# Decoder of two layers: cross-attention with gathered heads by transposition, the V product ahead of the output product, first masks ahead of the scores, and the norm's last step on GpSimd

## The chip, the core and the metric

The kernel runs on one core of a Trainium2 chip. The metric is the device time of one execution in microseconds (us), less is better. The core has five engines that run on their own and meet at semaphores: TensorE (PE in the profile, its weight loads PEld), VectorE (DVE), ScalarE (ACT), GpSimd (POOL) and SyncE (SP), which here issues DMAs. TensorE writes to PSUM, eight banks of 512 float32 columns by 128 partitions, called bank 0 to 7 below.

## The reference

Two decoder layers over x of 16 sequences, 128 tokens by 128 channels, in float32. Each layer has a mixer, a cross-attention to a context of 120 tokens, and a feed-forward part, and each part ends with a residual sum and a LayerNorm over the channels. The mixer of layer 0 is a selective scan, that of layer 1 a retention; the feed-forward parts are a soft mixture of experts and a two-matrix network. The change touches the two cross-attentions alone:

```python
q = _split_heads(query @ Wq + bq)            # 16 heads of 8 channels
k = _split_heads(key_ @ Wk + bk)
v = _split_heads(value @ Wv + bv)
score = jnp.einsum('bhqd,bhkd->bhqk', q, k) / jnp.sqrt(jnp.float32(dh))
score = jnp.where(mask == 0, jnp.float32(-1000000000.0), score)   # layer 0 only
attn = jax.nn.softmax(score, axis=-1)
out = jnp.einsum('bhqk,bhkd->bhqd', attn, v)
...
x = _layernorm(x + out @ Wo + bo, axis=-1)
```

Layer 1 does the same without a mask.

## The kernel before

All 16 sequences ("tiles" t = 0 to 15) stay in the SBUF tensor X. Each cross-attention is a pipeline of steps that is written once for each engine, as `step(j, par)` with t = 2j + par; `attention(lay, ln0)` builds it for layer `lay`, and u = 16 lay + t numbers the tiles of both layers. Steps -2 to 1 and the last four are written out, the ones between run in a hardware loop of two steps. Every engine works through its own step in the order of the code, so the order in the code is the order in time on that engine, and a wait holds all that stands behind it.

In step t, tiles t-1 to t+3 are in flight. The pieces, with the lines of the profile:

- TensorE: scores of tile t+1 (L1602, four matmuls into banks 2 to 5, each for four heads), in layer 0 the mask added to each of the four banks by a bf16 matmul (L1608); transposes of x and context of tile t+2 (L1637, L1638); the gather of tile t-1's heads into bank 1 (L1645, four matmuls by the selection matrix `sel9`); transposes of tile t's probabilities, quarters 0 and 1 (L1623); q, k and v of tile t+2 (L1652 to L1654); the transpose of tile t-1's normalised heads `on` (L1657); quarters 2 and 3 (L1623); the output product of tile t-1 with Wo (L1663); the V product of tile t (L1671, 16 small matmuls into bank 6).
- VectorE: for tile t+1, in two halves of eight heads, the maximum over each row of scores (L1154) and the subtraction (L1156); between the halves, for tile t-1, the reciprocal of the softmax sums (L1170) and the division (L1174), which gives `on`; in layer 0 the mask of tile t+2 (L1140 to L1145: a 0/1 flag, the flag times a large negative number, a minimum, a scale); the last step of tile t-2's LayerNorm (L1015, `ln_norm`); tile t-1's residual sum out of bank 1 (L996) and its moments (L1003, L1008); the copy of v of tile t+2 (L1189).
- ScalarE: the copy of x and context transposed (L813); quarters 0 and 1 out of PSUM (L804); the exponential of tile t+1's first half (L796 in layer 0, L798 in layer 1); q and k with their biases (L824, L825); the copy `oT` of the transposed `on` (L830); quarters 2 and 3 (L804); the second exponential; the copy `poT` of the V product (L840).
- GpSimd: the copy xs of x (L463), x plus output bias (L477, xr), k expanded by head for the scores (L482, kexp), then the rstd of tile t-1 (L407 adds epsilon, L409 takes the power -0.5, in `ln_rstd`).

The waits that the prediction follows: the residual sum on VectorE waits for the output product (semaphore a_out); the output product waits for `oT` (a_otc), which waits for the transpose of `on` (a_ot); the V product waits for quarters 2 and 3 (a_ptc); the first exponential waits for the first subtraction (a_sub); the maxima wait for the scores (a_s). GpSimd's k expansion waits for k (a_qk), and the scores wait for it (a_kexp). After each cross-attention, the last steps are interleaved by hand with the first pieces of the feed-forward part, which on TensorE begin with a transpose of X (L1686) in layer 0 and with `up(g, par)` (L1901, L1907) in layer 1.

## Time and profile before

| | us |
|---|---|
| median of 3 runs | 1039.52 (1038.76 to 1044.23) |
| profiled execution | 1039.93 |
| its span, first to last instruction | 1038.1 |
| PE busy | 860.9 (83%) |
| DVE busy | 777.2 (75%) |
| POOL busy | 557.2 (54%) |
| ACT busy | 497.2 (48%) |

The shares are means over stages with different limits. The cross-attention of layer 0 lies between about 254 and 397 us, that of layer 1 between about 855 and 1003 us of the span; the granted TensorE clock has a mean of 0.896 of full speed over the whole span.

### The profile page before, as it was taken

The numbers are of one execution on the slowest core, as the hardware profiler recorded it, in microseconds if no ns is written. First come the engines' busy times: TensorE is split into PE (matmuls) and PEld (weight loads), VectorE is DVE, ScalarE is ACT, GpSimd is POOL, SyncE is SP. The second block draws the span as 40 slices with busy tenths as digits, with TensorE's granted clock in tenths as the row PEclk, the third lists the DMA queues.
The fourth block names the chain that finished last, engine by engine and source line by source line (L and its number), as shares of the span: only waits on it lengthen the run. The fifth ranks groups of instructions, "written<-read, shape, count | busy, mean of one in ns | idle before, by whom it ended". The sixth has DMA issues, their size and how long they took to land.

```text
span 1038.1 us, 16005 instructions
## 1 busy us (share of the span) xinstructions
PE 860.9 (83%) x5450; PEld 516.7 (50%) x5458; DVE 777.2 (75%) x1174; ACT 497.2 (48%) x890; POOL 557.2 (54%) x456
## 2 busy tenths in 40 slices
PE   6949798988799986888888677998868858999775
PEld 3314343333566762223233237998546646777554
DVE  3756889988899965899999845996548874788623
ACT  3756676753676663454455522121212324677641
POOL 0345988973233322899999964775234522233222
PEclk9968999999999996788889878999868968899899
DMA  4200000000000000000000041101000000000001
GB/s 124 66 1 1 1 0 1 0 1 5 18 15 17 14 2 0 1 0 1 0 0 1 1 122 42 50 0 31 2 0 0 2 5 6 8 9 7 2 5 36
DMA packets 23326, 15.49 MB, mean 15 GB/s; under 512 B 9209, under 2 KB 19678, under 8 KB 23150
## 3 DMA queue, kind: packets, MB, share of 16 engines
q1 hardware_dynamic: 22846, 14.35, 5.2%
q8 instruction: 27, 0.44, 0.2%
q10 hardware_dynamic: 432, 0.53, 0.2%
q14 instruction: 21, 0.17, 0.1%
HBM read 13.81 MB, written 1.05 MB: 14 GB/s over the span
## 4 chain that ended last, share of the span: by engine, by line
PE 36%; DVE 23%; issue 17%; POOL 16%; ACT 5%; DMA 1%; DVEq 0%; POOLq 0%; ACTq 0%; another core or an unknown queue 0%; SPq 0%
POOL slots L502 4%; PE bank L1529 4%; POOL spare L515 3%; PE bank L1602 3%; DVE arena L1085 3%; PE bank L1793 3%; PE bank L1671 3%; POOL arena L507 2%; DVE arena L1154 2%; DVE spare L1085 2%; DVE slotsT L1085 2%; DVE arena L1156 2%; POOL spare L519 2%; PE bank L1785 2%; POOL slots L554 2%
## 5 line engine op out<-in xcount | busy, mean ns | idle before, releaser
L407 POOL TENSOR_SCALAR lnve<-lnmv 128x1 f32<-128x1 f32 (+1 forms) x72 | 21.3, 296 | 153.0 <-DVE lnmv L1008 153.0
L482 POOL TENSOR_TENSOR arena<-arena,hm 128x480 f32<-128x480 f32 x32 | 31.6, 986 | 132.2 <-ACT arena L825 132.2
L1154 DVE TENSOR_REDUCE arena<-bank 128x8 f32<-128x960 f32 x64 | 73.7, 1152 | 25.0 <-PE bank L1602 20.0
L432 POOL TENSOR_TENSOR arena<-slots,arena 128x2048 f32<-128x2048 f32 x16 | 72.1, 4526 | 36.4 <-ACT slots L754 23.6
L702 ACT ACTIVATE bank<-arena 128x508 f32<-128x508 f32 (+1 forms) x128 | 83.1, 685 | 9.0 <-DVE slotsT L1085 3.6
L804 ACT COPY arena<-bank 120x512 f32<-120x512 f32 x128 | 69.9, 606 | 31.6 <-PE bank L1623 31.1
L1715 PE MATMUL bank<-slots,X 128*128 128x512 f32 x128 | 73.6, 728 | 12.2 <-POOL slots L502 12.2
L1690 PE MATMUL bank<-phiT,xT 128*128 128x512 f32 x128 | 81.5, 723 | 0.7 <-DVE slots L1230 0.7
L1085 DVE TENSOR_TENSOR_SCAN arena<-bank,arena 128x1024 f32<-128x1024 f32 x32 | 71.7, 2272 | 12.9 <-ACT bank L702 10.6
L507 POOL TENSOR_TENSOR arena<-slotsT,mxp 128x2048 f32<-128x2048 f32 x16 | 72.4, 4525 | 12.7 <-DVE mxp L1219 12.7
L1156 DVE TENSOR_TENSOR arena<-bank,arena 128x960 f32<-128x960 f32 x64 | 74.1, 1158 | 2.2
L1623 PE MATMUL bank<-ident,arena 128*120 128x128 f32 x512 | 70.5, 282 | 0.4 <-ACT arena L804 0.4
L1529 PE MATMUL bank<-arena,ident 128*128 128x512 f32 x128 | 66.2, 642 | 1.6 <-DVE arena L1085 1.4
L1015 DVE TENSOR_SCALAR X<-lny,lnmv,lnrs 128x128 f32<-128x128 f32 (+1 forms) x80 | 54.1, 689 | 14.3 <-POOL lnrs L409 14.0
L502 POOL TENSOR_TENSOR slots<-slots,rD 128x2048 f32<-128x2048 f32 x16 | 58.2, 3637 | 12.0 <-DVE rD L1238 12.0
L1793 PE MATMUL bank<-phiT,slotsT 128*128 128x128 f32 x512 | 61.1, 279 | 0.0
L1623 PEld LDWEIGHTS bank<-ident,arena 128*120 128x120 f32 x512 | 59.7, 146 | 1.6 <-issue 0.8
L1793 PEld LDWEIGHTS bank<-phiT,slotsT 128*128 128x128 f32 x512 | 59.8, 196 | 0.0
L754 ACT COPY slots<-bank 128x512 f32<-128x512 f32 x56 | 32.8, 586 | 50.3 <-PE bank L1519 33.8
L1211 DVE TENSOR_REDUCE sm<-bank 128x32 f32<-128x1024 f32 x32 | 38.6, 1205 | 20.4 <-ACT slotsT L866 10.3
L1715 PEld LDWEIGHTS bank<-slots,X 128*128 128x128 f32 x128 | 28.7, 237 | 49.6 <-issue 34.7
L908 ACT COPY slotsT<-bank 128x512 f32<-128x512 f32 x32 | 17.3, 589 | 74.4 <-PE bank L1785 74.4
(260 smaller groups left out, 2148.4 us busy)
## 6 DMA issues: line engine op xcount, KB each, us to landing
rC<-in_ctx SPq DMA_DIRECT2D x32, 60.0 KB, 1.8
arena<-in_x SPq DMA_DIRECT2D x4, 256.0 KB, 2.8
arena<-in_c_decay SPq DMA_DIRECT2D x1, 1024.0 KB, 4.9
out<-X SPq DMA_DIRECT2D x4, 256.0 KB, 2.3
rC<-in_mask_Bx1xSxS_ik SPq DMA_DIRECT2D x16, 60.0 KB, 1.8
arena<-in_L_attn_W_in ACTq DMA_DIRECT2D x1, 256.0 KB, 3.5
arena<-in_L_attn_conv_w ACTq DMA_DIRECT2D x1, 256.0 KB, 4.4
arena<-in_L_ffn_W_fc SPq DMA_DIRECT2D x1, 256.0 KB, 2.9
```

Source lines behind the costliest of these rows:

```text
L432: pool.tensor_tensor(hb[(2 * q + c) % 4].rearrange("p (s n) -> p s n", s=4), Bb[:, q % 2, :].rearrange("p (s n) -> p s n", s=4), mid(dtx_a ...
L502: pool.tensor_tensor(v, v, bc(rD[:, t % 2, :].unsqueeze(2), PS), ALU.mult).then_inc(e_Dn, 1)
L507: pool.tensor_tensor(EC[:, t, :].rearrange("p (n s) -> p n s", s=PS), lgc[:, t % 2, :].rearrange("p (n s) -> p n s", s=PS), mid(mxp[:, t % ...
L702: ins = A(bank[:, 2 * hf + i, :].rearrange("p (j n) -> p j n", j=GT)[:, :, 1:P], dt_all[:, c, ds(GW * g, GW)].rearrange("p (j n) -> p j n" ...
L1085: dve.tensor_tensor_scan(h, bank[:, 2 * hf:2 * hf + 2, :].rearrange("p b n -> p (b n)"), h, 0.0, ALU.mult, ALU.add).then_inc(m_h, 1)
L1154: RED(m.rearrange("p b h n -> p b (h n)"), s, AX.X, ALU.max).then_inc(a_max, 1)
L1156: TT(sc[:, par, 8 * hf:8 * hf + 8, :].rearrange("p (b h) n -> p b h n", b=2), s, m.to_broadcast([P, 2, 4, SK]), ALU.subtract).then_inc(a_s ...
L1529: ins = MM(bank[:, 4 + c, :], I, hb[(2 * q + c) % 4][:, GW * n:GW * n + GW], start=False, stop=(q == 3 and n == 3))
L1623: ins = pe.transpose(bank[0:SK, 6 + r % 2, P * i:P * i + P], sc[:, par, 4 * r + i, :], I)
L1690: MM(bank[:, to, :], xT[:, t % 2, 0:P], phiT[:, 512 * i:512 * i + 512], start=True, stop=False)
L1715: ins = MM(bank[:, ACC[b], :], X[:, t, :], slots[:, t % 2, 512 * b:512 * b + 512], start=(t == 0), stop=(t == NT - 1), skip_group_check=True)
L1793: ins = MM(bank[:, 4 + par, 0:D], slotsT[:, par, c, :], Yt[:, c, :], start=(c == 0), stop=(c == EC_N - 1))
```

## The change

Five edits, all in the two cross-attentions.

1. Gather by transposition: the four matmuls by `sel9` (36 columns out) become four transposes (128 columns out) that fill all of bank 1, and VectorE reads heads there at a stride of 32 columns.
2. V product ahead of the output product, on TensorE. The transpose of `on` and the output product move behind it, to the end of the step; quarters 2 and 3 then follow q, k and v directly. On ScalarE quarters 2 and 3 come ahead of `oT`, and `poT` ahead of the second exponential.
3. First masks ahead (layer 0): the masks of banks 2 and 3 are written by `first_masks`, a step early, between the transpose of `on` and the output product, and the scores are added on top; the first half of the scores is then announced right after its matmuls, and the masks of banks 4 and 5 follow.
4. The mask on VectorE takes three instructions where it took four, the flag and its product in one.
5. The LayerNorm's last step on GpSimd: `ln_one` takes the place of `ln_rstd` and VectorE's `ln_norm`: mean subtracted, rstd, product, two new operations of 128 by 128. VectorE's residual sum gets a wait on x_ready of two tiles earlier.

The core of the diff:

```diff
+            def ln_one(e, par, t):
+
+                pool.wait_ge(lnmv_s, e + 1)
+                pool.tensor_scalar(lnve[:, par, 0:1], lnmv[:, par, 0:1, 1], LN_EPS, None, ALU.add).then_inc(lnve_s, 1)
+                y = lny[:, par, 0, :]
+                pool.tensor_tensor(y, y, lnmv[:, par, 0, 0:1].to_broadcast([P, D]), ALU.subtract)
+                pool.wait_ge(lnve_s, e + 1)
+                pool.tensor_tensor(lnrs[:, par, 0:1], lnve[:, par, 0:1], mhalf[:, 0:1], ALU.pow).then_inc(lnrs_s, 1)
+                pool.wait_ge(lnrs_s, e + 1)
+                pool.tensor_tensor(tile(X, t), y, lnrs[:, par, 0:1].to_broadcast([P, D]), ALU.mult).then_inc(x_ready, 1)
...
-                    TS(mflag[:, par, :], maskb[:, par, :], 0.0, None, ALU.is_equal).then_inc(a_flag, 1)
-                    dve.wait_ge(a_flag, 2 * t + 1)
-                    TS(mbias[:, par, :], mflag[:, par, :], MASKED, None, ALU.mult).then_inc(a_mb, 1)
+                    TS(mbias[:, par, :], maskb[:, par, :], 0.0, MASKED, ALU.is_equal, ALU.mult).then_inc(a_mb, 1)
...
-                    if ok(t - 2):
-                        ln_norm(ln0 + t - 2, par, t - 2, 1)
                     if ok(t - 1):
                         dve.wait_ge(a_out, u)
                         dve.wait_ge(a_xr, u)
+                        if not (num(t) and t < 3):
+                            dve.wait_ge(x_ready, ln0 + t - 2)
...
+                def first_masks(u, par):
+
+                    pe.wait_ge(a_mb, u + 1)
+                    if not (num(u) and u == 0):
+                        pe.wait_ge(a_sub, 2 * u - 1)
+                    for b in (0, 1):
+                        MM(bank[:, 2 + b, 0:4 * SK].rearrange("p (h n) -> p h n", h=4), identb[:, :], mid(mbias[:, par, :], 4), start=True, stop=False, skip_group_check=True)
...
-                            ins = MM(bank[:, 1, 36 * r:36 * r + 36], poT[:, 1 - par, r, :], sel9[:, :], start=True, stop=True)
+                            ins = pe.transpose(bank[:, 1, P * r:P * r + P], poT[:, 1 - par, r, :], I)
...
+                    if ok(t - 1):
+                        pe.wait_ge(a_on, u)
+                        pe.transpose(bank[:, 1, 0:D], on[:, 1 - par, :], I).then_inc(a_ot, 1)
+                    if lay == 0 and ok(t + 2):
+                        first_masks(u + 2, par)
+                    if ok(t - 1):
+                        pe.wait_ge(a_otc, u)
+                        MM(bank[:, 1, 0:D], oT[:, 1 - par, :], wo, start=True, stop=True).then_inc(a_out, 1)
```

How the orders change. TensorE, one step of layer 1 (written out, behind the loop), before:

```order
L1602 MATMUL bank<-arena 128x480 x4
L1637 MATMUL bank<-ident,xs 128x128
L1638 MATMUL bank<-ident,rC 128x120
L1645 MATMUL bank<-sel,arena 128x36 x4
L1623 MATMUL bank<-ident,arena 120x128 x8
L1652 MATMUL bank<-xT,wa 128x128
L1653 MATMUL bank<-xT,wa 128x120
L1654 MATMUL bank<-wa,xT 120x128
L1657 MATMUL bank<-ident,arena 128x128
L1623 MATMUL bank<-ident,arena 120x128 x8
L1663 MATMUL bank<-wa,arena 128x128
L1671 MATMUL bank<-arena 32x128 x16
```

and the same step now, where L1660 is the gather, L1679 the V product, L1684 the transpose of `on` and L1689 the output product:

```order
L1611 MATMUL bank<-arena 128x480 x4
L1652 MATMUL bank<-ident,xs 128x128
L1653 MATMUL bank<-ident,rC 128x120
L1660 MATMUL bank<-ident,arena 128x128 x4
L1638 MATMUL bank<-ident,arena 120x128 x8
L1667 MATMUL bank<-xT,wa 128x128
L1668 MATMUL bank<-xT,wa 128x120
L1669 MATMUL bank<-wa,xT 120x128
L1638 MATMUL bank<-ident,arena 120x128 x8
L1679 MATMUL bank<-arena 32x128 x16
L1684 MATMUL bank<-ident,arena 128x128
L1689 MATMUL bank<-wa,arena 128x128
```

The transpose of `on` and the output product stand behind the V product now, next to each other, with only the copy `oT` of ScalarE between them. In layer 0 two mask matmuls lie between the two as well.

ScalarE, one step of layer 1, before (L804 is a quarter, L798 an exponential, L830 `oT`, L840 `poT`):

```order
L813 COPY xT<-bank 128x248
L804 COPY arena<-bank 120x512 x2
L798 ACTIVATE arena<-arena 128x960
L824 ACTIVATE arena<-bank,ab 128x128
L825 ACTIVATE arena<-bank,ab 128x120
L830 COPY arena<-bank 128x128
L804 COPY arena<-bank 120x512 x2
L798 ACTIVATE arena<-arena 128x960
L840 COPY arena<-bank 128x512
```

and now, with L816 the quarters, L810 the exponentials, L845 `oT` and L850 `poT`:

```order
L825 COPY xT<-bank 128x248
L816 COPY arena<-bank 120x512 x2
L810 ACTIVATE arena<-arena 128x960
L836 ACTIVATE arena<-bank,ab 128x128
L837 ACTIVATE arena<-bank,ab 128x120
L816 COPY arena<-bank 120x512 x2
L845 COPY arena<-bank 128x128
L850 COPY arena<-bank 128x512
L810 ACTIVATE arena<-arena 128x960
```

`oT` moved behind quarters 2 and 3; the first exponential, q and k still stand ahead of these.

VectorE, one step of layer 0 now (L1165 maximum, L1167 subtraction, L1152 to L1156 the mask, L1008 the residual sum, L1200 the copy of v):

```order
L1165 TENSOR_REDUCE arena<-bank 128x8
L1167 TENSOR_TENSOR arena<-bank,arena 128x960
L1152 TENSOR_SCALAR arena<-rC 128x120
L1154 TENSOR_REDUCE arena<-arena 128x1
L1156 TENSOR_SCALAR arena<-arena 128x1
L1008 TENSOR_TENSOR lny<-bank,xr 128x128
L1015 BN_STATS lnst<-lny 128x6
L1020 BN_AGGR lnmv<-lnst 128x2
L1200 COPY arena<-bank 120x16x8
L1165 TENSOR_REDUCE arena<-bank 128x8
```

The norm and one mask instruction are gone; the residual sum, which waits for the output product, still stands ahead of the next tile's first maximum.

## Rows read from the trace of the kernel before

**Rows 1.** Windows: busy us (instructions) of each engine, granted PE clock, DMA.
```profile
300.00:340.00 40.00, 37.40 (x399) 27.20 (x398) 36.80 (x77) 28.29 (x57) 12.16 (x25) 1.00 0.06 15
920.00:960.00 40.00, 37.94 (x439) 28.64 (x438) 35.34 (x64) 30.74 (x64) 14.58 (x30) 1.00 0.03 8
```

**Rows 2.** Timeline, one layer 1 step: start, us, engine, line, [idle before <-releaser].
```profile
936.37 1.09 PE L1602 MATMUL bank<-arena 32*128 32x480 f32 x8
...
937.58 1.16 DVE L1154 TENSOR_REDUCE arena<-bank 128x8 f32<-128x960 f32 x1 [0.44 <-PE bank L1602]
937.66 0.98 PE L1645 MATMUL bank<-sel,arena 128*128 128x36 f32 x8
...
938.47 1.07 PE L1623 MATMUL bank<-ident,arena 128*120 128x128 f32 x8
938.77 1.16 DVE L1156 TENSOR_TENSOR arena<-bank,arena 128x960 f32<-128x960 f32 x1
...
940.10 1.02 ACT L798 ACTIVATE arena<-arena 128x960 f32<-128x960 f32 x1
...
941.25 0.37 ACT L825 ACTIVATE arena<-bank,ab 128x120 f32<-128x120 f32 x1
...
941.83 0.49 PE L1663 MATMUL bank<-wa,arena 128*128 128x128 f32 x2
...
942.32 1.08 PE L1671 MATMUL bank<-arena 120*32 120x128 f32 x32
...
942.94 0.28 DVE L996 TENSOR_TENSOR lny<-bank,xr 128x128 f32<-128x128 f32 x1
...
943.39 1.09 PE L1602 MATMUL bank<-arena 32*128 32x480 f32 x8
...
944.61 1.16 DVE L1154 TENSOR_REDUCE arena<-bank 128x8 f32<-128x960 f32 x1 [0.43 <-PE bank L1602]
```

**Rows 3.** Timeline, layer 1, a step without an output product.
```profile
864.12 0.35 ACT L825 ACTIVATE arena<-bank,ab 128x120 f32<-128x120 f32 x1
...
865.09 1.08 PE L1671 MATMUL bank<-arena 120*32 120x128 f32 x32 [0.56 <-ACT arena L804]
```

**Rows 4.** Timeline, the last step of layer 0.
```profile
395.00 0.33 PE L1657 MATMUL bank<-ident,arena 128*128 128x128 f32 x1 [0.68 <-DVE arena L1174]
...
395.68 0.49 PE L1663 MATMUL bank<-wa,arena 128*128 128x128 f32 x2 [0.36 <-ACT arena L830]
396.21 0.29 DVE L996 TENSOR_TENSOR lny<-bank,xr 128x128 f32<-128x128 f32 x1 [1.01 <-PE bank L1663]
```

**Rows 5.** Timeline, first maxima: ends of 13 steps (layer 0) and 11 (layer 1).
```profile
273.50 1.16 DVE L1154 TENSOR_REDUCE arena<-bank 128x8 f32<-128x960 f32 x1 [1.15 <-PE bank L1608]
...
376.06 1.16 DVE L1154 TENSOR_REDUCE arena<-bank 128x8 f32<-128x960 f32 x1 [0.33 <-PE bank L1608]
...
895.35 1.16 DVE L1154 TENSOR_REDUCE arena<-bank 128x8 f32<-128x960 f32 x1 [0.72 <-PE bank L1602]
...
972.62 1.16 DVE L1154 TENSOR_REDUCE arena<-bank 128x8 f32<-128x960 f32 x1 [0.63 <-PE bank L1602]
```

**Rows 6.** Timeline, layer 0: the first exponential of one step.
```profile
331.67 1.11 ACT L796 ACTIVATE arena<-arena 128x960 f32<-128x960 f32 x1
```

**Rows 7.** Timeline, layer 0: the masks on TensorE and the first maximum.
```profile
336.01 0.98 PE L1608 MATMUL bank<-arena,identb 128*128 128x480 bf16 x4
...
336.72 1.16 DVE L1154 TENSOR_REDUCE arena<-bank 128x8 f32<-128x960 f32 x1
```

**Rows 8.** Timeline, the last LayerNorm of layer 0's cross-attention.
```profile
404.07 0.22 POOL L407 TENSOR_SCALAR lnve<-lnmv 128x1 f32<-128x1 f32 x1
...
404.98 0.34 DVE L1015 TENSOR_SCALAR X<-lny,lnmv,lnrs 128x128 f32<-128x128 f32 x1 [4.32 <-POOL lnrs L409]
```

**Rows 9.** Groups by line, 920 to 960 us: busy us, mean ns, idle before.
```profile
L477 POOL TENSOR_TENSOR xr<-X,abr 128x128 f32<-128x128 f32 x6 | 2.7, 454 | 0.0
```

**Rows 10.** Windows of 10 us, the columns of rows 1.
```profile
880.00:890.00 10.00, 9.02 (x39) 6.45 (x39) 3.23 (x5) 1.30 (x3) 0.00 (x0) 0.55 0.02 6
```

More of the change, by code:

```diff
@@ L484, in step @@
                     if ok(t - 1):
-                        ln_rstd(ln0 + t - 1, 1 - par, 1)
+                        ln_one(ln0 + t - 1, 1 - par, t - 1)
                 return step
@@ L825, in step @@
                         A(kT[:, par, :], bank[:, 0, P:P + SK], ACT.Identity, bias=ab[:, lay, 1:2]).then_inc(a_qk, 1)
+                    if ok(t):
+                        probsT(u, par, 2)
+                        probsT(u, par, 3)
                     if ok(t - 1):
@@ L840, in step @@
                         act.copy(poT[:, par, :, :], bank[:, 6, :].rearrange("p (r n) -> p r n", r=4)).then_inc(a_po, 1)
+                    if ok(t + 1):
+                        probs(u + 1, 1 - par, 1)
                 return step
@@ L1139, in mask_bias @@
                         dve.wait_ge(a_exp, 2 * (t - 1))
-                    TS(mflag[:, par, :], maskb[:, par, :], 0.0, None, ALU.is_equal).then_inc(a_flag, 1)
-                    dve.wait_ge(a_flag, 2 * t + 1)
-                    TS(mbias[:, par, :], mflag[:, par, :], MASKED, None, ALU.mult).then_inc(a_mb, 1)
-                    RED(allm[:, par, :], mflag[:, par, :], AX.X, ALU.min).then_inc(a_flag, 1)
-                    dve.wait_ge(a_flag, 2 * t + 2)
-                    TS(escale[:, par, :], allm[:, par, :], -(HD ** -0.5), HD ** -0.5, ALU.mult, ALU.add).then_inc(a_esc, 1)
+                    TS(mbias[:, par, :], maskb[:, par, :], 0.0, MASKED, ALU.is_equal, ALU.mult).then_inc(a_mb, 1)
+                    dve.wait_ge(a_mb, t + 1)
+                    RED(allm[:, par, :], mbias[:, par, :], AX.X, ALU.max).then_inc(a_flag, 1)
+                    dve.wait_ge(a_flag, t + 1)
+                    TS(escale[:, par, :], allm[:, par, :], -(HD ** -0.5) / MASKED, HD ** -0.5, ALU.mult, ALU.add).then_inc(a_esc, 1)
                 def shift(u, par, hf):
@@ L1168, in step @@
                         dve.wait_ge(a_sel, u)
-                        o = bank[:, 1, 0:NH * (HD + 1)].rearrange("p (h n) -> p h n", h=NH)
+                        o = bank[:, 1, :].rearrange("p (h n) -> p h n", h=NH)
                         dve.reciprocal(rden[:, 1 - par, :, :], o[:, :, HD:HD + 1]).then_inc(a_rden, 1)
@@ L1253, in _ @@
             shift_D(0, 1)
-            ln_norm(LN_XA0 + NT - 1, 1, NT - 1, 1)
             for t in range(NT):
@@ L1601, in scores @@
                         q = slice(32 * b, 32 * b + 32)
-                        ins = MM(bank[:, 2 + b, 0:4 * SK], qT[q, par, :], kexp[q, par, :, :], start=True, stop=(lay == 1))
-                        if lay == 1 and b % 2 == 1:
+                        ins = MM(bank[:, 2 + b, 0:4 * SK], qT[q, par, :], kexp[q, par, :, :], start=(lay == 1 or b > 1), stop=(lay == 1 or b < 2), skip_group_check=True)
+                        if b == 1 or (b == 3 and lay == 1):
                             ins.then_inc(a_s, 1)
                     if lay == 0:
-                        pe.wait_ge(a_mb, u + 1)
-                        for b in range(4):
-                            ins = MM(bank[:, 2 + b, 0:4 * SK].rearrange("p (h n) -> p h n", h=4), identb[:, :], mid(mbias[:, par, :], 4), start=False, stop=True)
-                            if b % 2 == 1:
-                                ins.then_inc(a_s, 1)
+                        for b in (2, 3):
+                            ins = MM(bank[:, 2 + b, 0:4 * SK].rearrange("p (h n) -> p h n", h=4), identb[:, :], mid(mbias[:, par, :], 4), start=False, stop=True, skip_group_check=True)
+                        ins.then_inc(a_s, 1)
+                def first_masks(u, par):
[4 more added lines that the diff above has]
+                        MM(bank[:, 2 + b, 0:4 * SK].rearrange("p (h n) -> p h n", h=4), identb[:, :], mid(mbias[:, par, :], 4), start=True, stop=False, skip_group_check=True)
                 def probs_T(u, par, r):
@@ L1654, in step @@
                         MM(bank[0:SK, 0, 256:384], xT[:, par, P:P + SK], wv, start=True, stop=True).then_inc(a_qkv, 1)
-                    if ok(t - 1):
-                        pe.wait_ge(a_on, u)
-                        pe.transpose(bank[:, 1, 0:D], on[:, 1 - par, :], I).then_inc(a_ot, 1)
                     if ok(t):
@@ L1660, in step @@
                         probs_T(u, par, 3)
-                    if ok(t - 1):
-                        pe.wait_ge(a_otc, u)
-                        MM(bank[:, 1, 0:D], oT[:, 1 - par, :], wo, start=True, stop=True).then_inc(a_out, 1)
-                    if ok(t):
                         pe.wait_ge(a_v, u + 1)
```

9 lines of the change are left out of this document (2 added, 7 removed).

## The prediction, made before the changed kernel ran

> **What bounds the kernel now.** I read three views: the windows of the two cross-attentions, then the timeline of one step of each, then the timeline of their ends.
>
> The windows [rows 1] show two engines close together: of 40 us PE is busy 37.40 and DVE 36.80 in layer 0, 37.94 and 35.34 in layer 1, at full granted clock. So neither alone sets the pace. What does is seen in the step's timeline [rows 2], read as a loop from one scores start (936.37) to the next (943.39), 7.02 us: 1.21 to DVE's first maximum (937.58); 1.19 to the first subtraction, which ends 1.16 later (939.93); the exponential on ACT at 940.10; k at 941.25, 1.15 behind it (q lies between); the output product at 941.83, right after `oT`; the V product at 942.32; scores at 943.39, 1.07 behind. The DVE maximum of the next step waits 0.43 for the scores. Layer 1 repeats this 11 times in 972.62 - 895.35 = 77.27, 7.02 a step; layer 0 makes 13 steps in 376.06 - 273.50 = 102.56, 7.89 a step [rows 5].
>
> The part to hold on to: ACT does the first exponential, q and k ahead of quarters 2 and 3 of the same step, and the V product waits for those quarters. So the V product can't start before scores + maximum + subtraction + exponential + q + k + a copy. The output product could, as it needs only `oT`, and it filled that wait.
>
> **Part by part.**
>
> Gather by transposition. The gather takes 0.98 and the next group starts 0.81 behind it [rows 2]. Eight transposes end 1.07 after they start, so four cost about 0.45 of PE's order: 0.36 saved a step. In the loop this saves nothing, since PE then waits for ACT's quarters, which hang on DVE's subtraction. It counts in the last step of a stage, where the gather starts the chain. The stride of 32 on VectorE's two small reads I put at nothing; were it not, DVE has the slack computed below.
>
> V product ahead of the output product. Put the new loop together from rows, from one first maximum to the next, layer 1:
> - maximum to the end of the subtraction: 1.19 + 1.16 = 2.35 [rows 2];
> - exponential 0.03 later, as it no longer has quarters 0 and 1 ahead that end late (PE has them 0.36 earlier). Before it started 0.17 later: the bounds are 0.03 and 0.17;
> - exponential to k 1.15 [rows 2];
> - k to V product with `oT` out of the way: 865.09 - 864.12 = 0.97 [rows 3] (with it, 942.32 - 941.25 = 1.07 [rows 2]);
> - V product to what follows it on PE: 1.07 [rows 2];
> - now in series, where before it lay beside other work: transpose of `on`, `oT` on ACT, output product: 395.68 - 395.00 = 0.68; and on to the residual sum 396.21 - 395.68 = 0.53 [rows 4];
> - residual sum to the next maximum: 944.61 - 942.94 = 1.67, less 0.43 idle = 1.24 [rows 2]. DVE is in order, and the residual sum stands ahead of the next maximum, so this is on the path.
>
> Sum 2.35 + 0.03 + 1.15 + 0.97 + 1.07 + 0.68 + 0.53 + 1.24 = 8.02. Against 7.02 that is +1.00 a step. The scores path in parallel (output product to scores about 0.35, then 1.21) gives 1.56 where the residual sum gives 0.53 + 1.24 = 1.77: that is late next, by 0.21 less. For 11 steps +11.0. The first two full steps of the stage run partly beside the feed-forward weights and at a lower clock; I take +0.8 for both (bounds 0 and 2.0).
>
> Layer 0 has the same loop; its exponential takes 1.11 [rows 6] where layer 1's takes 1.02 [rows 2], so 8.02 + 0.09 = 8.11, against 7.89: +0.22 a step, 13 steps, +2.9.
>
> First masks ahead. Before, the first maximum of layer 0 came after scores and masks: the masks start about 1.02 behind the scores, the maximum 0.71 behind the masks [rows 7], 1.73 in all; now 1.21 as in layer 1. This 0.52 is why layer 0 loses 0.22 and not 0.7. The two masks lie between the transpose of `on` and the output product; two of four that end in 0.98 [rows 7] cost 0.4, less than the 0.68 which the output product waits for `oT` anyway. They need the mask from DVE, ready at maximum + 5.1 (four passes of 1.16 and the two small reads) + 0.5 (an estimate for its first instruction) against a need at maximum + 2.35 + 0.03 + 1.24 + 0.97 + 1.07 + 0.2 = 5.86: 0.2 to 0.3 of cover; beyond it each 0.1 costs 0.1 in each of 14 steps. At the start of the stage the first step gains 0.5.
>
> Mask in three instructions, norm off VectorE. The norm took 0.34 [rows 8] and about 0.25 of DVE's order; the mask saves about 0.14 more. DVE's work was 7.02 - 0.43 = 6.59 in layer 1, so about 6.3 now, against a loop of 8.02: it gains idle time. Nothing of it reaches the sum. The added wait on x_ready stands ahead of the residual sum, but asks for a tile two steps back.
>
> Norm on GpSimd. Two operations of 128 by 128; the nearest row is `xr` with 0.454 [rows 9]. They take 0.9 a step on an engine busy 12 to 15 of 40 us [rows 1], behind `kexp` in its order, so free inside the loop. At the ends they are on the path. Layer 0: DVE's norm starts 0.91 after L407 and ends at 1.25 [rows 8]; GpSimd's L407, subtraction, power, product come to about 1.85: +0.6. In layer 1 GpSimd copies X for the feed-forward part right behind its norm, twice: +0.9 each.
>
> The ends. In the last two steps of a stage no exponential is on the path, but quarters 2 and 3 and the V product (1.07) still come ahead of the pair that takes 0.68. Before, the output product ran between. I take +1.1 for step 14 (the V product alone) and +1.75 for step 15 (V product and 0.68), less 0.36 for a gather in step 16. Layer 0: step 14's is hidden behind the first logits but for about a half, so +1.75 in all (bounds 0.5 and 2.9), + 0.6 for the norm. Layer 1: 1.1 + 0.9 + 1.75 + 0.9 - 0.36 = +4.3 (bounds 2 and 6).
>
> PE's idle time. PE works about 6.1 of 8.02 us now where it was busy 37.94 of 40. The clock was full at that load. In the 10 us from 880 on, where PE had just waited, it was granted 0.55, close to the lower level of 1.2 GHz [rows 10], though busy 9.02 of 10. The rows don't tell at what load it falls. The Trainium skill, "TensorE: Matmul & The Clock Gate", section on HAM oscillation, says that idle gaps in each turn of a loop can throttle the engine again and again, so that each turn starts cold. By that rule the time would be the third rival's.
>
> **Sum**: layer 0 -0.5 + 2.9 + 1.75 + 0.6 = 4.7; layer 1 0.8 + 11.0 + 4.3 = 16.1; together 20.8. The profiled execution has a span of 1038.1 and a time of 1039.93, so 1.8 around it: 1038.1 + 20.8 + 1.8 = 1060.7. That execution lies 0.4 above the median, which leaves 1060.3.
>
> **Rivals.**
>
> Faster, about 1030. PE's idle before the output product (0.36 in [rows 4]) and the 0.52 of the masks go, and DVE's own work becomes the bound: about 7.4 in layer 0 and 6.3 in layer 1, 13 x 0.5 + 11 x 0.7 = 14 off, 4 back at the ends. For it: both busy engines lose work. Against it: the chain through ACT above holds none of that work, and comes to 8.02. It decides where quarters 2 and 3 come early enough for the V product to start 1.7 us sooner; the order on ACT rules that out unless one of my links is counted double.
>
> No change, about 1040. The new series is as long as I say only if the residual sum and the pair are really in series with the V product. If the loop closed through the scores alone and each link were at its lower bound (1.56 for 1.77, no added 0.1s), a step would come to about 7.6 in both layers: 13 x -0.3 + 11 x 0.6 = +3, and the ends 2.
>
> Much slower, 1075 to 1100: the clock. At the lower level PE's links in the loop (1.07, 0.33, 0.49) about double: up to +1.9 a step. Over all 24 steps that is +45, over a quarter of them +11. It decides from the load at which the grant falls. For it: PE idles nearly 2 us a step, in two pieces. Against: at 37.4 of 40 and somewhat below the grant stays full.
>
> **How the numbers follow.** Forecast and its near variants (the ends from 0.5 to 2.9 and 2 to 6, the exponential 0.03 or 0.17, the mask's cover gone) 0.70: 1052 to 1068. Clock partly down 0.14, of which 0.10 below 1076. Faster 0.09. No change 0.07. A range of 1046 to 1076 leaves out the 0.09, the 0.07 and 0.04 of the clock. A measurement of this kernel tells 0.5% (5 us) from no change, so faster 0.09, same 0.07, slower 0.84.
>
> **What would show it.** In the timeline of the changed kernel, layer 1: maxima 8.0 apart; DVE idle some 1.7 ahead of the residual sum, ended by the output product; PE idle ahead of the V product, ended by a quarter's copy, and 0.4 ahead of the output product, ended by `oT`. In layer 0: maxima 8.1 apart, no wait for masks ahead of the first maximum. The granted clock 1.00 in both windows. If the maxima are 7.0 or less apart in layer 1, the step that fails is the series V product, `on`, output product, residual sum, maximum. If they are over 8.5 apart, it is the clock, or GpSimd's added work ahead of something that I hold free.

## The result, and the profile after

The changed kernel takes 1069.99 us (median of 4 runs, 1062.69 to 1072.86) where the kernel before took 1039.65 beside it: ratio 1.0284, 95% interval 1.0244 to 1.0325. It is slower, by 28 to 30 us where 20.8 were forecast. The profiled execution has a span of 1066.5, 28.4 more than the 1038.1 before.

The windows of the two loops come first (start and end; length; busy time of PE, PEld, DVE, ACT, POOL; granted clock; DMA). They answer to [rows 1]:

```profile
275.00:382.00 107.00, 90.12 (x985) 63.55 (x986) 85.11 (x170) 74.75 (x145) 38.73 (x85) 1.00 0.05 13
902.00:943.00 41.00, 30.75 (x359) 22.99 (x355) 30.41 (x52) 27.52 (x55) 15.98 (x36) 1.00 0.03 8
943.00:970.00 27.00, 21.64 (x216) 15.66 (x217) 18.62 (x32) 16.59 (x33) 10.64 (x24) 0.88 0.02 7
```

PE and DVE both idle a sixth to a quarter of the time, where before they idled 5 to 12%: no engine is the bound, a chain is. The third row is the surprise: 27 us of layer 1 at a mean grant of 0.88. At the lower of the clock's two levels (1.2 instead of 2.4 GHz) some of PE's work takes nearly twice as long, as rows further down show (1.92 against 1.04).

The first maxima that frame the loops, as in [rows 5] (from the timeline of VectorE: start, length, what it reads, idle before and what ended it):

```profile
275.95 1.16 DVE L1165 TENSOR_REDUCE arena<-bank 128x8 f32<-128x960 f32 x1 [1.15 <-PE bank L1611]
...
381.91 1.15 DVE L1165 TENSOR_REDUCE arena<-bank 128x8 f32<-128x960 f32 x1
...
902.31 1.16 DVE L1165 TENSOR_REDUCE arena<-bank 128x8 f32<-128x960 f32 x1
...
993.52 1.15 DVE L1165 TENSOR_REDUCE arena<-bank 128x8 f32<-128x960 f32 x1
```

Layer 0: 105.96 in 13 steps, 8.15 each (7.89 before). Layer 1: 91.21 in 11 steps, 8.29 each (7.02 before); its first five, at full clock, take 8.19 each.

One step of layer 1 at full clock, from the timeline, in the order of the chain (against [rows 2] to [rows 4]):

```profile
918.61 1.16 DVE L1165 TENSOR_REDUCE arena<-bank 128x8 f32<-128x960 f32 x1
...
919.80 1.16 DVE L1167 TENSOR_TENSOR arena<-bank,arena 128x960 f32<-128x960 f32 x1
...
921.10 1.02 ACT L810 ACTIVATE arena<-arena 128x960 f32<-128x960 f32 x1
...
922.25 0.37 ACT L837 ACTIVATE arena<-bank,ab 128x120 f32<-128x120 f32 x1
...
923.15 1.08 PE L1679 MATMUL bank<-arena 120*32 120x128 f32 x32 [1.08 <-ACT arena L816]
...
924.17 0.33 PE L1684 MATMUL bank<-ident,arena 128*128 128x128 f32 x1
...
924.85 0.49 PE L1689 MATMUL bank<-wa,arena 128*128 128x128 f32 x2 [0.35 <-ACT arena L845]
...
925.47 0.29 DVE L1008 TENSOR_TENSOR lny<-bank,xr 128x128 f32<-128x128 f32 x1 [1.66 <-PE bank L1689]
...
926.93 1.16 DVE L1165 TENSOR_REDUCE arena<-bank 128x8 f32<-128x960 f32 x1 [0.23 <-issue]
```

Each row follows on the one above: maximum, subtraction (ends 920.96), exponential, k, V product (by way of a copied quarter), transpose of `on`, output product, residual sum, next maximum. This is the series that the forecast put together. DVE's wait of 1.66 ahead of the residual sum ends with the output product; PE's wait ahead of the V product is 1.08 and ends with a quarter's copy.

Two places lost what the loop did not. The start of layer 0, and the feed-forward part between the last steps of layer 1 (PE's rows):

```profile
264.63 0.98 PE L1625 MATMUL bank<-arena,identb 128*128 128x480 bf16 x2 [4.13 <-DVE arena L1152]
...
268.64 1.92 PE L1638 MATMUL bank<-ident,arena 128*120 128x128 f32 x8
...
1003.25 1.09 PE L1917 MATMUL bank<-ident,arena 128*128 128x128 f32 x4 [3.56 <-POOL arena L631]
1005.02 5.09 PE L1923 MATMUL bank<-arena 128*128 128x512 f32 x8 [0.68 <-ACT arena L986]
...
1018.80 1.11 PE L1917 MATMUL bank<-ident,arena 128*128 128x128 f32 x4 [3.47 <-POOL arena L631]
1020.59 5.84 PE L1923 MATMUL bank<-arena 128*128 128x512 f32 x8 [0.68 <-ACT arena L986]
...
1035.17 5.38 PE L1923 MATMUL bank<-arena 128*128 128x512 f32 x8 [0.68 <-ACT arena L986]
```

The same groups in the kernel before:

```profile
980.60 1.08 PE L1901 MATMUL bank<-ident,arena 128*128 128x128 f32 x4 [2.47 <-POOL arena L619]
982.36 5.93 PE L1907 MATMUL bank<-arena 128*128 128x512 f32 x8 [0.68 <-ACT arena L974]
...
994.28 0.66 PE L1901 MATMUL bank<-ident,arena 128*128 128x128 f32 x4 [1.48 <-POOL arena L619]
995.61 3.70 PE L1907 MATMUL bank<-arena 128*128 128x512 f32 x8 [0.68 <-ACT arena L974]
```

PE stands 4.13 for the second step's mask before it may do the masks, and so the scores behind them; the eight transposes that follow take 1.92, where the next eight take 1.04. And it stands 3.5 for GpSimd ahead of each of the first two feed-forward groups (2.47 and 1.48 before). The eight products of the first three groups then take 5.09, 5.84 and 5.38, where they take 3.70 at full clock. Only the first group was slow in the kernel before too (5.93), so against it the three groups lose 3.0 in products.

The difference of the two profiled executions, by stretches between the same instructions of both:

| stretch | forecast | measured |
|---|---|---|
| up to the third first maximum of layer 0 | -0.5 | +2.45 (0.5 of it ahead of the stage) |
| 13 steps of layer 0 | +2.9 | +3.4 |
| end of layer 0, to the last tile's transpose | +2.35 | +2.2 |
| stages between | 0 | -0.8 |
| first to fifth first maximum of layer 1 | +0.8 | -0.3 |
| 11 steps of layer 1 | +11.0 | +13.9 |
| rest, to the end | +4.3 | +7.5 |
| sum | +20.8 | +28.4 |

### The profile page after: what moved, and what is told of

Same layout as the page of the kernel before. It is cut to its first block, busy times and chain, and to the rows that moved or that the text cites. A ratio compares the mean times of both kernels' runs of the same rounds, so it can differ in the third digit from the quotient of the medians.

```text
span 1066.5 us, 15805 instructions
## 1 busy us (share of the span) xinstructions
PE 849.5 (80%) x5322; PEld 503.3 (47%) x5330; DVE 762.4 (71%) x1126; ACT 500.4 (47%) x890; POOL 580.6 (54%) x520
## 4 chain that ended last, share of the span: by engine, by line
PE 38%; DVE 19%; issue 17%; POOL 16%; ACT 8%; DMA 1%; ACTq 0%; POOLq 0%; DVEq 0%; another core or an unknown queue 0%; SPq 0%
POOL slots L514 4%; PE bank L1538 4%; POOL spare L527 3%; PE bank L1679 3%; ACT arena L816 3%; DVE arena L1097 3%; PE bank L1809 3%; PE bank L1611 2%; POOL arena L519 2%; PE bank L1801 2%; DVE spare L1097 2%; DVE slotsT L1097 2%; PE bank L1923 2%; POOL spare L531 2%; POOL slots L566 2%
## 5 line engine op out<-in xcount | busy, mean ns | idle before, releaser
L1165 DVE TENSOR_REDUCE arena<-bank 128x8 f32<-128x960 f32 x64 | 73.7, 1152 | 19.0 <-PE bank L1611 17.9
L1097 DVE TENSOR_TENSOR_SCAN arena<-bank,arena 128x1024 f32<-128x1024 f32 x32 | 71.8, 2278 | 12.9 <-ACT bank L714 10.6
L816 ACT COPY arena<-bank 120x512 f32<-120x512 f32 x128 | 69.1, 596 | 19.2 <-PE bank L1638 19.2
L1706 PE MATMUL bank<-phiT,xT 128*128 128x512 f32 x128 | 78.0, 694 | 0.0
L1167 DVE TENSOR_TENSOR arena<-bank,arena 128x960 f32<-128x960 f32 x64 | 74.1, 1158 | 2.2
L414 POOL TENSOR_SCALAR lnve<-lnmv 128x1 f32<-128x1 f32 x32 | 7.1, 222 | 113.9 <-DVE lnmv L1020 113.9
L1679 PE MATMUL bank<-arena 120*32 120x128 f32 x1024 | 34.6, 275 | 36.0 <-ACT arena L816 36.0
L406 POOL TENSOR_SCALAR lnve<-lnmv 128x1 f32<-128x1 f32 (+1 forms) x40 | 14.1, 354 | 75.6 <-DVE lnmv L1020 75.6
```

The lines of the kernel that those rows point to most:

```text
L816: act.copy(pT[0:SK, par, 4 * r:4 * r + 4, :], bank[0:SK, 6 + r % 2, :].rearrange("p (h n) -> p h n", h=4)).then_inc(a_ptc, 1)
L1097: dve.tensor_tensor_scan(h, bank[:, 2 * hf:2 * hf + 2, :].rearrange("p b n -> p (b n)"), h, 0.0, ALU.mult, ALU.add).then_inc(m_h, 1)
L1165: RED(m.rearrange("p b h n -> p b (h n)"), s, AX.X, ALU.max).then_inc(a_max, 1)
L1167: TT(sc[:, par, 8 * hf:8 * hf + 8, :].rearrange("p (b h) n -> p b h n", b=2), s, m.to_broadcast([P, 2, 4, SK]), ALU.subtract).then_inc(a_s ...
L1706: MM(bank[:, to, :], xT[:, t % 2, 0:P], phiT[:, 512 * i:512 * i + 512], start=True, stop=False)
```

## The experiments

In all of them a "step" is the mean distance of first maxima over the same 13 steps of layer 0 and 11 of layer 1.

| kernel | median us | ratio to before, 95% interval | step layer 0 | step layer 1 |
|---|---|---|---|---|
| changed | 1070.0 | 1.0284 [1.0244, 1.0325] | 8.15 | 8.29 |
| changed, again | 1070.5 | 1.0269 [1.0233, 1.0306] | 8.15 | 8.29 |
| changed, filled | 1060.7 | 1.0183 [1.0145, 1.0221] | 8.17 | 8.10 |
| order alone | 1089.2 | 1.0456 [1.0417, 1.0495] | 9.71 | 8.56 |
| order alone, filled | 1078.1 | 1.0371 [1.0340, 1.0403] | 8.92 | 8.46 |
| order and gather | 1070.9 | 1.0288 [1.0250, 1.0326] | 8.60 | 8.27 |
| changed, `on` first | 1055.7 | 1.0127 [1.0085, 1.0169] | 7.92 | 7.56 |
| the rest, old order | 1038.2 | 0.9964 [0.9936, 0.9992] | 7.56 | 6.83 |
| the rest, norm on DVE | 1032.7 | 0.9927 [0.9901, 0.9953] | 7.57 | 6.83 |
| gather alone | 1027.3 | 0.9864 [0.9835, 0.9893] | 7.51 | 6.84 |
| the rest, k late | 1050.6 | 1.0105 [1.0074, 1.0135] | 7.81 | 7.87 |
| gather, q late | 1021.3 | 0.9839 [0.9810, 0.9868] | 7.40 | 6.88 |
| gather, q late, filled | 1023.9 | 0.9861 [0.9834, 0.9888] | 7.40 | 6.89 |

Theory 1: the new order puts the V product, `on`, the output product, the residual sum and the next maximum in series, and what is above the forecast is the clock. Theory 2: the order costs little, and norm or masks cost most.

**Order alone.** On the kernel before, both listings reordered as in the change:

```
             probs_T(u, par, 2); probs_T(u, par, 3)
-            (on transposed ahead of them; output product behind them)
+            V product
+            on transposed; output product
 ACT:
-            oT; quarters 2, 3; probs(u + 1, 1); poT
+            quarters 2, 3; oT; poT; probs(u + 1, 1)
```

> The kernel before with nothing but the new order: the V product ahead of the transpose of `on` and the output product on PE, quarters 2 and 3 ahead of `oT` and the second exponential last on ACT. Gather, masks and norm stay as they were. Theory 1 (the order alone makes the new series): about 1065 us. Layer 1 maxima 8.2 to 8.3 us apart (8.15 in the changed kernel, and quarters 0 and 1 end 0.36 later here, which holds the first exponential up by 0.1), layer 0 about 8.5 (its first maximum again waits for all masks, 1.73 behind the scores instead of 1.21). Theory 2 (the order costs little, and the norm on GpSimd with its wait ahead of the residual sum, or the masks, cost most): under 1050 us, layer 1 maxima near 7.2.

1089.2, so theory 2 falls: the order costs all of the loss and more. But 24 us over what theory 1 gave. The windows of this kernel:

```profile
274.00:317.00 43.00, 36.64 (x329) 24.31 (x326) 30.81 (x60) 23.36 (x46) 9.81 (x20) 0.84 0.05 12
317.00:344.00 27.00, 22.09 (x242) 16.47 (x242) 22.20 (x46) 16.96 (x33) 7.31 (x15) 1.00 0.05 14
...
917.00:1000.00 83.00, 64.26 (x742) 49.85 (x742) 63.35 (x107) 53.61 (x109) 24.38 (x50) 1.00 0.02 7
```

Seven of the 13 steps of layer 0 (four in the first row) lie where the grant is 0.84 and take 10.1 to 10.6; those at full clock take 8.9, and layer 1 8.46. Both are longer than expected, as this timeline of a step in layer 0 shows: the exponential (L796) does not follow the subtraction, which ended at 318.43, but waits for ACT's copies of quarters 0 and 1:

```profile
317.27 1.16 DVE L1156 TENSOR_TENSOR arena<-bank,arena 128x960 f32<-128x960 f32 x1
317.89 1.07 ACT L804 COPY arena<-bank 120x512 f32<-120x512 f32 x2 [0.92 <-PE bank L1623]
...
318.85 1.11 ACT L796 ACTIVATE arena<-arena 128x960 f32<-128x960 f32 x1
```

**The rest with the old order.** The changed kernel, both listings put back; the two first masks behind the V product.

```
+            on transposed
             probs_T(u, par, 2); probs_T(u, par, 3)
+            output product; V product; first_masks(u + 2, par)
-            V product; on transposed; first_masks(u + 2, par); output product
```

> The changed kernel with the old order back on PE and ACT; gather by transposition, three-instruction mask, norm on GpSimd stay, and the first two masks now stand behind the V product, right ahead of the scores. Theory 1: 1038 to 1042 us: layer 1 maxima 6.85 apart (7.02 less the 0.15 by which the first exponential starts earlier), layer 0 7.7 to 7.8, together 3 to 4 us less, and the norm on GpSimd gives 2.4 back at the stages' ends. Theory 2: 1055 us or more, with a wait of DVE ahead of the residual sum that ends with GpSimd.

1038.2, as theory 1 said. With the order undone the loss is gone. Layer 0's step is shorter than expected, 7.56 instead of 7.7 to 7.8; the gather's run below tells why.

**Filled, and once more.** Transposes that nobody reads:

```
             probs_T(u, par, 3)
+            pe.wait_ge(a_on, u)
+            for _ in range(8):
+                pe.transpose(bank[:, 1, 384:512], I, I)
 up(g), g < 2, ahead of pe.wait_ge(f_xs, 2 * g + 1):
+                for _ in range(24):
+                    pe.transpose(bank[:, 0, 384:512], I, I)
```

> The changed kernel with transposes of the identity that nobody reads, to keep PE at work while it waits: 8 ahead of each V product (PE idles 1.1 to 1.2 us there, 8 take about 0.9) and 24 ahead of each of the first two transposes of the feed-forward part (PE idles 3.5 there). Theory 1 with the clock (PE's idle pulls the granted clock down for parts of layer 1's attention and for the feed-forward products behind the waits, and this is what lies above the forecast): 1060 to 1064 us, granted clock 1.00 all through layer 1's attention, maxima 8.15 apart in every step, and the runs within 3 us of each other. Rival (the clock falls for another reason, or costs nothing): 1066 to 1073 us as without, with the same spread. If the added transposes stand in the way, each step is longer by up to 0.2, 5 us in all, at full clock.

> The changed kernel itself once more, for a second profiled execution. If the clock is what differs between its executions (1062.7 to 1072.9 us), then layer 1's maxima are 8.15 apart on average wherever the granted clock is 1.00 and 8.6 to 9.0 where it is about 0.84, and the number of such steps, with the clock in the feed-forward part, accounts for the difference between this execution's span and 1066.5. If the spread has another cause, steps at full clock differ from 8.15.

More work on PE makes the kernel 10 us faster. The unfilled kernel's second profile has its long steps at the very same place (8.72, 8.63 and 8.96 us), in the filled one none is left. That second profile is 2.0 us longer than the first, with equal steps; its first two groups of feed-forward products take 6.77 and 6.68 instead of 5.09 and 5.84. So the clock behind those waits accounts for that difference. First the window of the changed kernel's second execution, then the filled one's window and its feed-forward rows:

```profile
943.00:970.00 27.00, 21.82 (x219) 15.80 (x218) 18.83 (x31) 16.93 (x34) 10.51 (x24) 0.87 0.03 7
```

```profile
898.00:987.00 89.00, 76.98 (x869) 60.16 (x869) 65.73 (x111) 60.58 (x121) 34.82 (x76) 1.00 0.02 7
```

```profile
996.86 0.65 PE L1925 MATMUL bank<-ident,arena 128*128 128x128 f32 x4 [0.85 <-POOL arena L631]
998.18 3.70 PE L1931 MATMUL bank<-arena 128*128 128x512 f32 x8 [0.68 <-ACT arena L986]
...
1012.38 3.70 PE L1931 MATMUL bank<-arena 128*128 128x512 f32 x8 [0.68 <-ACT arena L986]
```

Between the profiles of the changed kernel and the filled one, layer 1's 11 steps differ by 91.21 - 89.13 = 2.1, all from there on to the end by 72.98 - 67.50 = 5.5. So 7.6 us lie between lower and full clock where work was put in. Not all of them are the change's cost: the kernel before has 2.2 of the same kind in it, with its first group at 5.93. Some 5 us are the change's, 2.1 in layer 1's steps and 3.0 in the products. The wait for GpSimd is still there in the filled kernel (24 transposes take 2.78 of it, 0.85 are left); what went is what it did to the products behind it. One expectation fell short: the runs of the filled kernel still spread over 6.4 us, so the spread has other places too. From the last first maximum of layer 0 to the first of layer 1, where nothing is filled, the filled execution took 467.8 and the other 471.4, so part of the difference between the two comes from elsewhere and stays open.

**`on` first.** Of the series only one piece is taken out:

```
+            on transposed                      (ACT: oT ahead of quarters 2, 3)
             probs_T(u, par, 2); probs_T(u, par, 3)
             V product
-            on transposed
             first_masks(u + 2, par); output product
```

> The changed kernel with the transpose of `on` and the copy `oT` back ahead of quarters 2 and 3; only the output product itself stays behind the V product (in layer 0 the two masks stand between them). Theory 1 (each piece put in series behind the V product costs its length): the transpose of `on` and `oT`, 0.68, leave the series, `oT` adds 0.1 ahead of the quarters: layer 1 maxima 7.5 to 7.6 apart instead of 8.15, still 0.7 over the old order's 6.85, since output product, residual sum and next maximum stay in series; layer 0 about 8.0, as the masks (0.4) are now in the series too. In all 1055 to 1062 us. Rival (it is the mere place of the output product, through the buffers that it frees, or DVE's order): 8.1 as before, 1068 or more.

1055.7 us, with 7.56 and 7.92, all near the numbers said. Over the first five steps of layer 1, at full clock in both, 8.19 became 7.64: 0.55, the 0.68 less the 0.1 for `oT` ahead of the quarters. The pieces cost what their rows say. What is left over the old order, 7.56 - 6.83, I put down to the output product and what hangs on it, behind the V product; no run separates it further.

**Norm, gather, k late.**

```
 norm back on VectorE:  - pool: ln_one(...)        + pool: ln_rstd(...), dve: ln_norm(...)
 gather alone, on the kernel before:
-   ins = MM(bank[:, 1, 36 * r:36 * r + 36], poT[:, 1 - par, r, :], sel9[:, :], start=True, stop=True)
+   ins = pe.transpose(bank[:, 1, P * r:P * r + P], poT[:, 1 - par, r, :], I)
 k late, ACT:           - probs; q; k; oT; quarters 2, 3    + probs; oT; quarters 2, 3; q; k
        and on VectorE at t = -1:   - shift(0, 0); shift(0, 1); mask_bias(1)    + mask_bias(1); shift(0, 0); shift(0, 1)
```

> The kernel with the old order and the rest of the change, but with the norm's last step back on VectorE. If the norm on GpSimd is free inside the loops and costs at the ends of the stages (0.5 at layer 0's, 0.8 ahead of each feed-forward group of layer 1): 1.5 to 3 us under that kernel with the norm on GpSimd (1038.2). Inside the loops DVE waits 0.5 to 0.6 ahead of each first maximum, and the norm takes 0.25: periods 7.56 and 6.85 as there. If the norm on DVE is in the way, periods grow by up to 0.25, 24 times, and the time is 1040 or more.

> The kernel before with the gather by transposition alone. It ends 0.36 earlier on PE, so quarters 0 and 1 leave ACT earlier and the first exponential starts 0.03 instead of 0.17 behind the subtraction: layer 1 maxima 6.88 apart instead of 7.03. Layer 0 the same 0.1 to 0.15, 7.75, and what is left to 7.56 belongs to the masks. In all 3 to 4 us less than before and no loss at the start of layer 0 (third maximum 7.25 behind the second). If the gather gives all of it, layer 0 comes to 7.56; if nothing, 7.89 and 7.03.

> A version meant to be faster: old order with the rest of the change, and two moves. On ACT q and k go behind quarters 2 and 3, so that the V product no longer waits for them; and VectorE makes the second step's mask ahead of the first maximum, so that the second step's masks don't hold up its scores. If the chain maximum, subtraction, exponential, q, k, quarters, V product, scores sets the pace, as I hold: quarter 2 is then bound by its transposes, the V product starts 0.35 to 0.45 earlier, and DVE's wait of 0.5 ahead of the maximum nearly goes: layer 1 6.45 to 6.55 apart, layer 0 7.15 to 7.25, 8 to 9 us less in 24 steps, and 1.5 to 2 at the start of layer 0: 1027 to 1030. If DVE or GpSimd's later `kexp` is the bound, the periods stay within 0.1 of 6.85 and 7.56, and the time is 1036.

The norm: 5.5 us between the medians (some 4 by the two ratios to before), more than the 1.5 to 3 I held for it, steps unchanged. The intervals of the two ratios overlap a little, so that the norm costs something here is likely and not shown. From layer 1's last first maximum to the end the profiles give 69.3 with it on GpSimd and 63.8 without. PE waits 3.02 instead of 2.47 for the first feed-forward group, and the products behind it run slower, in three groups out of four against one (rows of the first kernel, then of the second):

```profile
974.21 5.76 PE L1924 MATMUL bank<-arena 128*128 128x512 f32 x8 [0.67 <-ACT arena L986]
...
987.70 5.40 PE L1924 MATMUL bank<-arena 128*128 128x512 f32 x8 [0.68 <-ACT arena L986]
```

```profile
975.22 5.40 PE L1926 MATMUL bank<-arena 128*128 128x512 f32 x8 [0.68 <-ACT arena L986]
...
987.54 3.70 PE L1926 MATMUL bank<-arena 128*128 128x512 f32 x8 [0.68 <-ACT arena L986]
```

The gather alone gives 1.4%, against 3 to 4 us expected. Layer 1 came to 6.84 as said, but layer 0 to 7.51: the whole 0.38 is the gather's, and the masks, with the old order, give nothing. The rows of one step of layer 0: the exponential (L796) follows the copies of quarters 0 and 1, 0.03 after the subtraction's end at 322.62, where in the kernel before it came 0.5 behind (its subtraction ended at 370.49 and its exponential began at 371.00):

```profile
321.46 1.16 DVE L1156 TENSOR_TENSOR arena<-bank,arena 128x960 f32<-128x960 f32 x1
321.67 1.07 ACT L804 COPY arena<-bank 120x512 f32<-120x512 f32 x2 [0.51 <-PE bank L1623]
...
322.65 1.09 ACT L796 ACTIVATE arena<-arena 128x960 f32<-128x960 f32 x1
```

4.9 us of the 12.1 between the profiles come from layer 0's steps, 2.0 from layer 1's, 1.9 from the end, and the other 3.3 from the starts, the end of layer 0 and the stages between, where the grant also differs; that part I did not take apart.

K late was meant to be faster and is 12 us slower than the kernel it changes. `kexp` of a step feeds the very next scores, which I had taken to be a step further on:

```profile
923.38 0.38 ACT L845 ACTIVATE arena<-bank,ab 128x120 f32<-128x120 f32 x1
...
923.94 0.99 POOL L494 TENSOR_TENSOR arena<-arena,hm 128x480 f32<-128x480 f32 x1 [4.43 <-ACT arena L845]
...
925.06 1.09 PE L1613 MATMUL bank<-arena 32*128 32x480 f32 x8 [1.18 <-POOL arena L494]
```

k, GpSimd's `kexp` and the scores, which now wait 1.18 for it. The mask made early did let the second maximum come at 7.12 instead of 8.08 behind the first.

**What of the order's cost is clock, what is gather.**

> The kernel before with the new order alone (1089 us), and 8 transposes of the identity that nobody reads ahead of each V product, to keep PE at work in its wait of 1.17. If its seven steps of 10.1 to 10.6 us in layer 0 are long because the granted clock is 0.83 there, and not by the order itself, then all steps of layer 0 come to 8.9, layer 1 stays at 8.45, and the time is 1072 to 1078 us (some 11 us from layer 0, 2 to 5 from the feed-forward part not, as nothing is filled there). If the long steps have another cause, they stay and the time is 1086 or more.

> The new order and the gather by transposition, masks and norm as before. In the new order the first exponential waits for quarters 0 and 1, 0.42 behind the subtraction; with the shorter gather that falls to 0.1: layer 1 maxima 8.15 apart instead of 8.45, layer 0 8.6 instead of 8.9 at full clock, which leaves about 0.45 for masks and norm to bring it to the changed kernel's 8.15. In all 8 us less than the order alone by the steps, 1081, and less than that, down to 1068, where the clock is held. If the gather gives nothing in the new order, 1089 as without it.

Layer 0's steps come to 8.92 in the mean, none over 9.31, when PE is kept at work (its window below). The medians differ by 11, to the upper edge of what was said, and the ratios by 0.85%, some 9 us. The long steps were the clock.

```profile
302.00:391.00 89.00, 81.47 (x872) 63.05 (x871) 73.30 (x151) 56.48 (x110) 23.49 (x49) 1.00 0.04 11
```

With the gather, the order costs 1070.9, the changed kernel's own time: full-clock steps are 8.51 in layer 0 and 8.11 in layer 1 (its first five). So masks and norm bring the changed kernel nothing in sum. Together they give 0.36 a step in layer 0 (8.51 to 8.15, about 4.7 us). That it is the masks' part is read from the rows and not run alone: with order and gather DVE waits 0.35 to 0.64 for the mask matmuls ahead of each first maximum that comes at full clock, in the changed kernel at most 0.39, and for the scores. The start of layer 0 (2.45) takes part of it back, and the rest may be the norm at the ends.

**Better than both.** ACT does q between quarters 2 and 3, on top of the gather alone; then PE filled ahead of the feed-forward groups.

```
-   q; k; oT; quarters 2, 3
+   k; oT; quarter 2; q; quarter 3
 filled as well: 18 and 10 transposes of the identity ahead of f_xs of groups 0 and 1
```

> A version meant to beat both kernels: the kernel before with the gather by transposition (1027.3), and on ACT q moves from ahead of k to between quarters 2 and 3. The chain exponential, q, k, `oT`, quarter 2, output product, V product loses the 0.25 that q took, and `kexp` starts earlier too; DVE's wait ahead of the first maximum (0.23 in layer 0, 0.28 in layer 1) is what can be had. Chain theory: maxima 7.28 and 6.6 apart instead of 7.52 and 6.85, 5 to 6 us less: 1021 to 1023. If quarter 3, now 0.25 later behind q, holds the V product's last four groups, or DVE's order is the bound, the gain is under 2 us.

> That version, with 18 and 10 transposes that nobody reads ahead of the first two transposes of the feed-forward part, where PE waits 2.5 and 1.5 for GpSimd's norm and copies. If it is PE's wait there that pulls the clock down (the first eight feed-forward products took 5.93 in the kernel before, the second eight 3.70 at full clock), the first eight come to 3.7 and the time falls by 2 to 3 us. If the clock falls for another reason, no difference.

At 0.9839 of the time before it is the fastest kernel of the study, but its interval overlaps that of the gather alone (0.9864), so only the gather's part is shown. The step gained 0.1 in layer 0 and nothing in layer 1. Its profiled execution (1031.68) is the slowest of its six, but its steps are at full clock. The rows of one step in layer 1 say why:

```profile
917.45 1.00 ACT L798 ACTIVATE arena<-arena 128x960 f32<-128x960 f32 x1
...
918.05 0.33 PE L1660 MATMUL bank<-ident,arena 128*128 128x128 f32 x1 [0.68 <-DVE arena L1177]
...
918.24 1.09 PE L1626 MATMUL bank<-ident,arena 128*120 128x128 f32 x8
...
918.61 0.26 ACT L830 COPY arena<-bank 128x128 f32<-128x128 f32 x1
...
919.16 0.39 PE L1666 MATMUL bank<-wa,arena 128*128 128x128 f32 x2
...
919.57 1.17 PE L1674 MATMUL bank<-arena 120*32 120x128 f32 x32
```

The transposes of quarters 2 and 3 (918.24) stand behind the transpose of `on`, which waited for DVE, and the output product starts only behind them, at 919.16, though `oT` had been copied since 918.87. The V product comes 2.12 after the exponential, 2.21 without the move. In the old order PE's own listing is as late as ACT's. The four transposes of each quarter ahead of `on` would be the next try; it was not made. Filling did what it should in the profile (the first eight products took 3.70 where they took 6.40 in the other's), but the medians do not tell the two apart: a third group, in both, fell to 5.40.

## Why the prediction was right, and where it was off

The change of the time was forecast too small, 20.8 against 28.4. The 7.6 between them are, by the table of stretches: +3.0 at the start of layer 0, +0.5 and +2.9 in the steps, -1.1 in layer 1's first steps, -0.8 in the stages between, and +3.2 at the end.

**Right: sign and mechanism.** The V product ahead of the output product makes the loss, through the series V product, `on`, `oT`, output product, residual sum, next maximum. The order alone gives it, the order undone takes it away, and `on` first takes the part of it that the rows give to `on` and `oT`. For the forecast 8.02 (layer 1) and 8.11 (layer 0) a step, 8.19 and 8.15 were measured at full clock.

**Off by 0.1 to 0.2 a step: short terms of the series.** Output product to residual sum is 0.62, not 0.53; the residual sum to the maximum takes 1.46 in one step and 1.17 in the next, not 1.24; the exponential comes 0.14 and 0.03 behind the subtraction in turn. The other way, k to the V product took 0.90, not 0.97, and the V product to `on` 1.02, not 1.07. In all 8.32 and 7.98 in alternation, the two halves of the program's loop. In the longer one DVE idles behind the copy of v (0.23 in layer 1, up to 0.39 in layer 0, there ended by the scores). So the path through the scores, put at 1.56 from the output product and 0.21 short of being late, is not short: the maximum comes 2.08 behind the output product.

**Wrong: the clock held at full.** The step is "At 37.4 of 40 and somewhat below the grant stays full", with the clock a rival that the sum leaves out. It was true of layer 0, but three steps of layer 1 took 8.6 to 9.0, and three groups of feed-forward products 5.1 to 5.8 instead of 3.7, of which one was slow before as well. That is some 5 of the 7.6 us that are missing. That the filled kernel took 1060.7 where 1060.3 was forecast is luck in part: it is also rid of the 2.2 that the kernel before loses, its stages between are 3.6 shorter than the changed kernel's with nothing filled there, and layer 0's start is as long as without. I had asked what idle time costs inside the loop, and not what PE's added waits of 1.1 and 2.0 ahead of two feed-forward groups do to the products after them. The Trainium skill, "TensorE: Matmul & The Clock Gate", section on HAM oscillation, says that idle gaps in each turn of a loop throttle the engine turn after turn. The runs agree in part: with the order alone seven of 13 steps were slow, in the changed kernel none of 13 in layer 0 and three of 11 in layer 1, though PE idles in every one of them.

**Wrong: the start of layer 0.** "At the start of the stage the first step gains 0.5": it lost 2.0. The first step's masks now stand ahead of the last 16 products of the stage before in PE's order (0.75). The second step's mask is made by DVE only behind both maxima of the first, and PE waits 4.1 for it ahead of masks and scores. In the kernel before it waited 3.59 for GpSimd at this place, so that the wait alone costs 0.1, but the clock comes back later behind it: the third maximum is 8.39 behind the second, not 7.25. I had worked out this wait for steps inside the loop, and there it holds.

**Wrong: the gather.** "In the loop this saves nothing, since PE then waits for ACT's quarters": it saves 0.38 in layer 0 and 0.17 in layer 1. The quarters 0 and 1 hold the exponential up, in layer 0 by 0.5, and I had read only layer 1's step, where it is 0.17. The prediction contradicts itself here: its sum for the step starts the exponential 0.03 behind the subtraction because quarters 0 and 1 come earlier, which is the gather's doing. That is why the sum came out nearly right all the same: the order with the gather takes 1070.9, without it 1089.2.

**Near in size: the ends.** Layer 0's took 2.2 against 2.35. Of layer 1's, up to the transposes of the first and the second group, 1.75 and 1.87 were added against 2.0 and 2.3; the second includes 0.84 by which the first group's products happened to be faster than before. The norm's part was put too high: its last step on GpSimd takes 1.68 from L414 to its end, not 1.85, as the two operations take 0.40 each and not 0.45.

## What to carry to other kernels

When an instruction is moved ahead in an in-order engine, write out the whole turn of the loop from one instruction back to itself: what was beside other work may now be in series. Ask of each new wait of TensorE not only whether something hides it but what stands behind it, since the products behind a wait may run at the lower clock. And take a change of several parts apart: here one part was worth -1.4%, another +4.6%, and their sum told of neither.

## What the runs showed that I had not expected

Transposes that nobody reads, put into TensorE's waits, made the same kernel faster by 1% (1.0284 to 1.0183), and another one by 0.8% (1.0456 to 1.0371). The clock's fall came at the same place in both executions of the changed kernel: the same three steps were slow. With the same instructions behind nearly the same wait of 4.13 and 4.14, the eight transposes after it took 1.91 in one kernel and 1.04 in another that differed only in where the norm is done. What decides it, the rows do not show.
